# One-core transformer block: attention of all sequences first, then the experts on rows that the chip sorts by expert

### What is the reference?

```python
h = einsum('bsd,bdh->bsh', x, W[cat_ids]) + b[cat_ids]
x = x + attention(h)                 # 16 heads of 8, low-rank scores of rank 32, causal softmax
y = x
du = zX*lap_x(y) + zY*lap_y(y) + zR*y*(1.0 - y)
logits = du @ Wg                     # 8 experts
top_vals, top_idx = top_k(logits, 2)
weights = softmax(top_vals) placed at top_idx
for e in range(8):
    u, v = du @ W1[e], du @ W2[e]    # 128 -> 256
    out += ((u * sigmoid(u) * v) @ W3[e]) * weights[..., e]
x = x + out
```

### What was edited?

The interleaving is gone. One loop over steps runs all 32 attention groups; the end of each pair (projection, stencil, expert scores) is spread over the steps that follow its last group. Once two pairs have their two chosen experts per token (1,024 rows), matmuls with a triangle and with ones count each row's rank in its expert, VectorE works out the row number, and eight indirect DMAs from GpSimd scatter the rows to DRAM, sorted by expert, each expert's part filled up to blocks of 128 rows: 15 blocks always suffice. The experts of the blocks are read into TensorE's registers. Each block is fetched, transposed, split, multiplied by the weights of its one expert, transposed again, multiplied by W3, and scattered by an indirect DMA to its tokens' places in DRAM. There are two rounds of 15 blocks, one for each half of the batch; the results of a round are fetched, added to the residual and stored. The blocks of the first round start at the step behind the last attention group. Both sorted arrays in DRAM are filled with empty rows beforehand.

```diff
-    SLOTS = 2 * E
     GROUPS = 2 * QR
+    ALL = GROUPS * PAIRS
+    ROUNDS = 2
+    BLOCKS = 2 * (B // ROUNDS) + E - 1
+    ROWS = 128 * BLOCKS
+    TOKENS = T * B // ROUNDS
+    WIDE = D + 2
+    FIRST = ALL + 1
+    STEPS = FIRST + ROUNDS * BLOCKS + 4
...
+        def tail_step(S, ahead):
+            n = S - GROUPS - ahead
+            return n // GROUPS if n >= 0 and n % GROUPS == 0 and n // GROUPS < PAIRS else None
+        def block_at(n):
+            return n if 0 <= n < ROUNDS * BLOCKS else None
...
+        sorted_in = [nc.dram_tensor(f"sorted_in{r}", [ROWS, WIDE], F32).ap() for r in range(ROUNDS)]
+        token_out = [nc.dram_tensor(f"token_out{r}", [2 * TOKENS + ROWS, D], F32).ap() for r in range(ROUNDS)]
...
+            def fetch_blocks(r, i):
+                first, end = chunk_slots(i)
+                if r:
+                    for j in range(4):
+                        if y_out_count(end - 1, j):
+                            sp.wait_ge(y_out[j], y_out_count(end - 1, j))
+                sp.dma_start(block_in[:, first:end, :],
+                             sorted_in[r][128 * first:128 * end].rearrange("(n s) w -> s n w", s=128))\
+                  .then_inc(block_got[i], 16)
+            def fetch_results(r):
+                for j in range(4):
+                    sp.wait_ge(y_out[j], y_out_count(BLOCKS * (r + 1) - 1, j))
+                if r:
+                    sp.wait_ge(out_done, 32)
+                for q in range(2):
+                    for k in range(2):
+                        first = TOKENS * k + 2 * T * q
+                        sp.dma_start(y_back[:, q, :, k, :],
+                                     token_out[r][first:first + 2 * T].rearrange("(b t) d -> t b d", b=2))\
+                          .then_inc(y_in[q], 16)
+            def store(r):
+                for q in range(2):
+                    p = 2 * r + q
+                    sp.wait_ge(both_sum[q], r + 1)
+                    sp.dma_start(out[2 * p:2 * p + 2].rearrange("b t d -> t b d"), y_back[:, q, :, 0, :])\
+                      .then_inc(out_done, 16)
...
+            for r in range(ROUNDS):
+                sp.dma_start(sorted_in[r].rearrange("(s n) w -> s n w", n=BLOCKS), block_in[:, :, :])\
+                  .then_inc(fill_out, 16)
             through_dram(2)
...
+            sp.wait_ge(fill_out, 16 * ROUNDS)
+            sp.wait_ge(scattered[0], 16 * 8)
+            for i in range(4):
+                fetch_blocks(0, i)
+            sp.wait_ge(scattered[1], 16 * 8)
+            for i in range(4):
+                fetch_blocks(1, i)
+            fetch_results(0)
+            store(0)
+            fetch_results(1)
+            store(1)
+            sp.wait_ge(out_done, 16 * PAIRS)
...
+            def scatter_tokens(r, j):
+                if j == 0:
+                    pool.wait_ge(row_done, r + 1)
+                    pool.wait_ge(du_twice, 2 * r + 2)
+                    pool.wait_ge(gate2_done, 4 * r + 4)
+                    pool.wait_ge(fill_out, 16 * ROUNDS)
+                pool.indirect_dma_start(
+                    out=sorted_in[r], out_offset=bass.IndirectOffsetOnAxis(ap=row_u[:, r, j:j + 1], axis=0),
+                    in_=rows[:, 2 * r + j // 4, j // 2 % 2, j % 2, :], in_offset=None).then_inc(scattered[r], 16)
+            def scatter_results(n):
+                r, i = n // BLOCKS, n % BLOCKS
+                pool.wait_ge(y_cp, n + 1)
+                pool.indirect_dma_start(
+                    out=token_out[r],
+                    out_offset=bass.IndirectOffsetOnAxis(ap=block_in[:, i, D + 1:D + 2].bitcast(U32), axis=0),
+                    in_=y_rows[:, n % 4, :], in_offset=None).then_inc(y_out[n % 4], 16)
...
+            for S in range(GROUPS + 4, STEPS + 1):
...
+                p = tail_step(S, 4)
+                if p:
+                    repeat_du(p)
+                for half in range(2):
+                    p = tail_step(S, 9 + half)
+                    if p is not None and p % 2:
+                        for j in range(4 * half, 4 * half + 4):
+                            scatter_tokens(p // 2, j)
+                n = block_at(S - FIRST - 3)
+                if n is not None:
+                    scatter_results(n)
+                for i in range(4):
+                    if S == FIRST + BLOCKS + 7 + i:
+                        add_results(0, i // 2, i % 2)
...
+            def round_block(n):
+                act.wait_ge(xb_tr, n + 1)
+                if n >= 3:
+                    act.wait_ge(uv_done, n - 2)
...
+            def copy_hidden(n):
+                act.wait_ge(hid_tr, n + 1)
+                if n >= 2:
+                    act.wait_ge(y_mm, n - 1)
+                nc.scalar.activation(hiddenT[:, n % 2, :, :], hidden_bank().rearrange("h (c t) -> h c t", c=2),
+                                     ACT.Copy).then_inc(hid_cp, 1)
+            def copy_y(n):
+                act.wait_ge(y_mm, n + 1)
+                if n >= 4:
+                    act.wait_ge(y_out[n % 4], 16 * (n // 4))
+                nc.scalar.activation(y_rows[:, n % 4, :], y_bank(n), ACT.Copy).then_inc(y_cp, 1)
...
+            def place_tokens(r):
...
+                dve.wait_ge(rank_mm, r + 1)
+                nc.vector.tensor_tensor(more[:, :, :], spread(ps_o[:, 8 * E:9 * E]), full_f[:, :, :], ALU.is_gt)\
+                    .then_inc(more_done, 1)
...
+                dve.wait_ge(place_done, r + 1)
+                nc.vector.tensor_tensor(place_own[:, :, :], place[:, :, :],
+                                        chosen[:, 2 * r:2 * r + 2, :, :].rearrange("t p j e -> t (p j) e"),
+                                        ALU.mult).then_inc(own_done, 1)
+                dve.wait_ge(own_done, r + 1)
+                with nc.allow_low_precision(reason="sums of whole numbers below 2048, exact in float32"):
+                    nc.vector.tensor_reduce(row_u[:, r, :], place_own[:, :, :], AX, ALU.add).then_inc(row_done, 1)
+                    dve.wait_ge(passed_done, r + 1)
+                    nc.vector.tensor_reduce(expert_of[:, r, :], passed[:, :, :], AX, ALU.add).then_inc(expert_done, 1)
...
+            def block_rest(n):
+                dve.wait_ge(x_hi_done, n + 1)
+                if n >= 3:
+                    dve.wait_ge(uv_done, n - 2)
+                nc.vector.tensor_tensor(x_lo[:, n % 3, :], x_bank(n), x_hi[:, n % 3, :].bitcast(F32), ALU.subtract)\
+                    .then_inc(x_lo_done, 1)
...
+            def gate_hidden(n):
+                dve.wait_ge(silu_done, n + 1)
+                if n >= 3:
+                    dve.wait_ge(hid_tr, n - 2)
+                nc.vector.scalar_tensor_tensor(hidden[:, n % 3, :], silu_u[:, n % 2, :],
+                                               block_in[:, n % BLOCKS, D:D + 1], ps_uv[n % 2][:, HID:2 * HID],
+                                               ALU.mult, ALU.mult).then_inc(hid_done, 1)
...
+            def rank_tokens(r):
+                if r == 0:
+                    pe.wait_ge(c_route, 2)
+                pe.wait_ge(chosen_done, 2 * r + 2)
+                each = chosen[:, 2 * r:2 * r + 2, :, :].rearrange("t p j e -> t (p j) e")
+                mm(ps_o[:, 0:8 * E], before_b[:, :], each, start=True, stop=False, skip_group_check=True)
+                for j in range(8):
+                    last = mm(ps_o[:, E * (j + 1):9 * E], ones_b[:, :], each[:, j:j + 1, :].to_broadcast([T, 8 - j, E]),
+                              start=False, stop=j == 7, skip_group_check=True)
+                last.then_inc(rank_mm, 1)
+            def transpose_block(n):
+                r, i = n // BLOCKS, n % BLOCKS
+                pe.wait_ge(block_got[chunk_of(i)], 16 * (r + 1))
+                if n >= 2:
+                    pe.wait_ge(x_lo_done, n - 1)
+                else:
+                    pe.wait_ge(exp_done, ALL - 1 + n)
+                nc.tensor.transpose(x_bank(n), block_in[:, i, 0:D], ident[:, :]).then_inc(xb_tr, 1)
+            def expert_up(n, e):
+                pe.wait_ge(x_hi_done, n + 1)
+                pe.wait_ge(x_lo_done, n + 1)
+                if n >= 2:
+                    pe.wait_ge(hid_done, n - 1)
+                w_hi = w12_hi[:, :, bass.ds(e, 1), :]
+                w_lo = w12_lo[:, :, bass.ds(e, 1), :]
+                mm(ps_uv[n % 2][:, :], x_hi[:, n % 3, :], w_hi, start=True, stop=False)
+                mm(ps_uv[n % 2][:, :], x_lo[:, n % 3, :], w_hi, start=False, stop=False)
+                mm(ps_uv[n % 2][:, :], x_hi[:, n % 3, :], w_lo, start=False, stop=True).then_inc(uv_done, 1)
+            def transpose_hidden(n):
+                pe.wait_ge(hid_done, n + 1)
+                if n >= 1:
+                    pe.wait_ge(hid_cp, n)
+                else:
+                    pe.wait_ge(pT_cp, ALL)
+                for c in range(2):
+                    last = nc.tensor.transpose(hidden_bank()[:, 128 * c:128 * c + 128],
```

(246 more changed lines are left out.)

648 lines of the change are left out of this document (248 added, 400 removed).

### What did one profiled run look like?

The page is one execution under the profiler, slowest core; times in us unless marked ns, Lnnn a source line. Parts: engine busy times, 40 slices in busy tenths (PEclk is TensorE's granted clock), DMA queues, the critical chain, the costliest instruction groups (busy, mean ns, idle before and its releaser), DMA issues.

```text
span 163.6 us, 3937 instructions
## 1 busy us (share of the span) xinstructions
PE 151.8 (93%) x1313; PEld 126.7 (77%) x1313; DVE 130.4 (80%) x386; ACT 95.6 (58%) x370; POOL 35.9 (22%) x74
## 2 busy tenths in 40 slices
PE   6997799986979999999999999999999999999972
PEld 6774454543668888888988888888888999989972
DVE  3549997899967778779897787798977789888983
ACT  0305698876787777766587777665877533323220
POOL 7923794276121100022010000320100031010000
PEclk9999999999999999999999999999999999999999
DMA  3779769636813750000010000000100000010001
GB/s 95 199 130 359 216 165 204 187 93 148 182 42 82 174 120 2 4 0 0 6 32 0 6 0 0 4 0 0 36 2 2 4 0 0 0 34 4 0 0 32
DMA packets 11214, 10.49 MB, mean 64 GB/s; under 512 B 1514, under 2 KB 10218, under 8 KB 10762
## 3 DMA queue, kind: packets, MB, share of 16 engines
q1 hardware_dynamic: 9722, 9.70, 22.9%
q0 software_dynamic: 320, 0.12, 1.1%
q10 hardware_dynamic: 1152, 0.43, 1.0%
HBM read 8.15 MB, written 2.10 MB: 63 GB/s over the span
## 4 chain that ended last, share of the span: by engine, by line
PE 78%; DVE 13%; issue 3%; DMA 2%; ACT 1%; POOL 1%; DVEq 0%; POOLq 0%; ACTq 0%
PE ps_y L1203 18%; PE ps_uv L1189 10%; PE ps_uv L1190 8%; PE ps_t L1131 8%; PE ps_uv L1191 7%; PE ps_m L1145 5%; PE ps_s L1112 4%; DVE k_head L703 3%; PE ps_s L1119 3%; PE ps_s L1114 2%; DVE probsT L690 2%; DMA cond_b_sb<-in_L_cond_b_dram 2%; DVE neg_max L681 1%; PE ps_uv L1067 1%; PE ps_s L1158 1%
## 5 line engine op out<-in xcount | busy, mean ns | idle before, releaser
L543 ACT ACTIVATE probs<-ps_s,neg_max 128x128 f32<-128x128 f32 x128 | 45.1, 371 | 5.4 <-DVE neg_max L681 4.9
L1189 PE MATMUL ps_uv<-duT_hi,w_hi 128*128 128x256 f32 x104 | 34.1, 328 | 0.0
L1203 PE MATMUL ps_y<-w_sb,hidden 128*128 128x128 f32 x208 | 32.8, 281 | 0.3 <-DVE acc L851 0.3
L828 DVE SCALAR_TENSOR_TENSOR silu_u<-tanh_u,ps_uv 128x256 f32<-128x256 f32 x48 | 20.1, 420 | 14.9 <-ACT tanh_u L575 14.2
L575 ACT ACTIVATE tanh_u<-ps_uv 128x256 f32<-128x256 f32 x52 | 20.1, 387 | 16.7 <-PE ps_uv L1191 15.1
L1190 PE MATMUL ps_uv<-duT_lo,w_hi 128*128 128x256 f32 x104 | 29.2, 281 | 0.0
L1191 PE MATMUL ps_uv<-duT_hi,w_lo 128*128 128x256 f32 x104 | 29.2, 280 | 0.0
L1203 PEld LDWEIGHTS ps_y<-w_sb,hidden 128*128 128x128 f32 x208 | 27.3, 191 | 0.7 <-issue 0.5
L543 ACT ACTIVATION_READ_ACCUMULATOR probs<-ps_s,neg_max 128x1 f32 x128 | 26.9, 211 | 0.0
L554 ACT ACTIVATE probsT<-ps_t 128x512 f32<-128x512 f32 x24 | 14.4, 599 | 17.7 <-PE ps_t L1131 17.7
L1189 PEld LDWEIGHTS ps_uv<-duT_hi,w_hi 128*128 128x128 f32 x104 | 19.6, 188 | 3.8 <-issue 3.6
(11 more groups left out here) (180 smaller groups left out, 251.5 us busy)
## 6 DMA issues: line engine op xcount, KB each, us to landing
w_nat<-in_L_ffn_W_dram SPq DMA_DIRECT2D x2, 1024.0 KB, 7.0
stacks<-q_trip SPq DMA_DIRECT2D x9, 192.0 KB
stacks<-k_trip SPq DMA_DIRECT2D x9, 192.0 KB
k_trip<-qk_parts SPq DMA_DIRECT2D x15, 64.0 KB, 2.1
q_trip<-qk_parts SPq DMA_DIRECT2D x9, 64.0 KB, 2.1
x_nat<-in_x_dram SPq DMA_DIRECT2D x2, 256.0 KB, 3.6
out_dram<-result SPq DMA_DIRECT2D x4, 128.0 KB, 1.8
cond_w_sb<-in_L_cond_W_dram SPq DMA_DIRECT2D x6, 64.0 KB, 3.2
```

The lines of the kernel that those rows point to most:

```text
L543: last = nc.scalar.activation(probs[:, g % 2, c, :], ps_s[g % 2][:, T * c:T * c + T], ACT.Exp, bias=neg_max[:, g % 2, c:c + 1], accum_out= ...
L828: nc.vector.scalar_tensor_tensor(silu_of(f, s), tanh_u[:, s % 2, :], 1.0, uv_bank(f, s)[:, 0:2 * T], ALU.add, ALU.mult).then_inc(silu_done, 1)
L1189: mm(into, w_hi, duT_hi[:, :], start=True, stop=False)
L1203: last = mm(ps_y[e % 2][:, D * b:D * b + D], hidden_of(f, s)[:, b, :], w3_sb[:, e, c, :], start=c == 0 and b == 0, stop=c == 1, skip_group ...
```

### What were the times without the change?

| of the profiled execution | before |
|---|---|
| its own time / its span | 165.31 us / 163.6 us |
| TensorE busy (matmul) | 151.8 us (93%) |
| VectorE busy | 130.4 us (80%) |
| ScalarE busy | 95.6 us (58%) |
| GpSimd busy | 35.9 us (22%) |
| share of the chain that ended last: TensorE, VectorE, DMA | 78%, 13%, 2% |
| granted TensorE clock, share of full speed | 1.00 |
| 50 to 130 us: TensorE busy | 80.00 of 80.00 us |

### What happened to the run time?

Change in run time: +25.3%.

The changed kernel takes 207.74 us (median of 4 runs, 206.23 to 209.04) against 165.76 us before: ratio 1.253, 95% interval 1.2415 to 1.2651. It is slower by 42 us, where 157 us was forecast, and outside the range of 144 to 174 us.

What follows compares the result with a forecast made beforehand. The prediction took TensorE to bound the kernel where the change acts. Attention to 87 us, 48 us of blocks, 10 us between rounds and 10 us of tail made 155 us of span; 2 us more gave 157 us, range 144 to 174.

Steps and rivals of the forecast that it cites:

- attention: Attention phase: from 36.8 us the remaining 24 groups at 2.1 us each, ending near 87 us.
- 30 blocks of 1.6 us: Expert blocks on TensorE: 30 blocks in place of 64 slots, 1.6 us each (1.45 to 2.0), 48 us.
- 10 us between the rounds: Between the two rounds of blocks: last two pairs routed only after attention, GpSimd issuing eight token scatters, about 10 us.
- 10 us at the end: Tail after the blocks: last scatter, fetch, two sums and store, about 10 us.
- The strongest case for the other side: GpSimd's 46 scatters, over 1.5 us each, pace blocks to 2.0 us; gap 18 us, end near 177 us; slower: 0.31.
- 2.1 us per group: Attention groups: VectorE's row maximum, most probability copies and pairs' ends, estimated at 2.0 to 2.3 us per group.

### Why was the prediction wrong?

The forecast was 157 us, faster, by a sum of four terms up to the span's 155 us: attention, 30 blocks of 1.6 us, 10 us between the rounds, 10 us at the end. The halved expert work came as forecast. The sum had no term for the register loads, which stop TensorE once in each round and stand in the diff, it undersized the scatters, and it had attention too short.

| | forecast | changed kernel | one load per round, plain DMAs |
|---|---|---|---|
| attention ends | 87 us | 105.5 us | 98 us |
| stop before the first block | none | 9.2 us | none |
| first product of a block to the last matmul, with the gap between rounds | 58 us | 78.4 us | 59.2 us |
| from the last matmul to the end of the span | 10 us | 14.2 us | 9.3 us |
| span | 155 us | 207.3 us | 166.5 us |

**The main cause: 30 register loads in TensorE's queue and 46 indirect scatters in GpSimd's.** TensorE reads the experts of a round, 15 numbers, in a row before the round's first product. TensorE stood still for 9.2 us before round one and 7.9 us before round two; nothing behind the reads in its queue is issued, and from 106 to 114 us no engine of the core is busy at all. The reads have no rows of their own; 9.2 us over 15 makes 0.61 us each, an estimate. With one read per round, and its expert used for all 15 blocks, the kernel took 187.4 us, 20.3 less. With the 46 scatters alone replaced by plain DMAs of the same bytes, rows left unsorted, it took 190.7 us (188.75 and 192.65), 17 less; with both, 168.1 us, where before had 165.3. So these two are 39.6 of the 42 us lost, and they add up. Against the forecast of 157 us, 11 us are left then, and they are attention's: it ended at 98 us where 87 was forecast. The Trainium skill, "DMA: Bandwidth & Descriptors", section "Latency and other measured facts", gives about 600 ns as the floor of a tensor_load. The 0.61 us here would agree, but no run shows that a read of a register from SBUF is that operation.

**The step that failed first: the register loads were left out.** The prediction counted what a block does on TensorE, matmuls and transposes, and 1.6 us for it was near: at full clock blocks mostly stood 1.46 to 1.48 us apart. It had no term for the loads, though they were quoted in the diff, in the queue of the engine that it named as the bound. That they hurt is a matter of place: with the same 30 loads spread, one behind each block's first products, the kernel took 190.8 us, 17 us less than in a row, and blocks stood 0.19 us further apart than with one read per round.

**The scatters were mis-sized, in the sum and in the case against it.** The strongest case for the other side had a scatter at over 1.5 us, pacing the blocks, and 177 us in all; a scatter measured 1.26 us from one start to the next, but 46 of them in a queue in order cost more than their own pace. Eight held back GpSimd's part of the third pair's diffusion, on which VectorE, and then attention, waited 5.28 us; with plain DMAs attention took 63.6 us from the second pair on, where it took 68.9 with the scatters. The second round's eight took 11 us of the queue (133.6 to 144.7 us) with one result between them, and TensorE waited 7.0 us for the rows. At the end the last matmul was over at 193.1 us, and its result, copied by 193.4 us, stood behind a row of scatters and began to move at 195.8 us. That queue had fallen behind since 182 us, where GpSimd's four sums of round one's results stand between the scatters and put them 1.9 us apart, with blocks 1.5 us apart. The sum had 10 us each for the gap and the tail, where the tail measured 14.2 us with the scatters and 9.3 without, and nothing for attention.

**Attention was mis-sized, and that part is not explained.** The forecast had 2.1 us per group from the busy time of VectorE; from 36.6 to 105.5 us it took 2.9, and 2.6 with both causes removed (36.7 to 98.1 us). The estimate took the busiest engine for the pace, but no engine was busy all the time: from 60 to 84 us TensorE was for 20.1 us, ScalarE for 17.0 and VectorE for 16.7. The reading that fits is that the engines hand a group round and wait for each other in turn, and that expert slots filled those waits before, when TensorE was busy for 80.00 of 80.00 us; no run shows it by itself. Giving back full clock with filler work ended attention no sooner (106 us), and taking each pair's diffusion a step later gave nothing (170.7 against 168.1 us). Which hand-over sets the pace stays open.

**What the low clock cost is not settled.** TensorE ran at 1.00 before and 0.832 on average after. Filled with idle transposes it had 1.00 from 60 to 114 us, and the kernel still took 208.2 us; that shows that this filler work wins nothing, and no more, since the transposes take TensorE's time themselves. Behind the register loads the cost can be read: the first two blocks of round two took 5.3 us at 0.52 and 2.95 us at 1.00 with the filler. In attention the numbers differ. It ended at 105.5 us with 0.88 from 60 to 84 us and at 105.9 us with 0.78 (loads spread), but with the scatters replaced 3.6 us sooner at 0.99 than at 0.86. Ten runs of the kernel with both causes removed went from 164.6 us at 0.947 to 170.4 us at 0.898; which of the two brings the other, no run shows.

What was right: 30 blocks in place of 64 slots take less TensorE time (140.8 us busy after, 151.8 before, at a lower clock), and the overlap is what pays for it. Without loads and scatters the change only comes out even, at 1.001 of the time before: what the experts save, attention without slots between its groups loses.

### What carries over to other kernels?

Price what an engine's queue does between its computing instructions: a register load of some 0.6 us looks like nothing in a listing, and 15 in a row stopped the core for 9.2 us. Put such loads one at a time behind work that is already issued. And before leaving out half the work on the engine that bounds a kernel, ask what that work was hiding: here the groups of the last three pairs, whose waits the experts had filled, took 61 to 69 us when they stood alone.

### What did the runs show of the hardware?

- TensorE goes on with issued matmuls while its queue reads registers: 75 transposes ran during 15 loads, in 9.99 us.
- A load that cost about 0.6 us in a row of 15 cost 0.19 us per block with issued matmuls ahead of it.
- An indirect scatter of 128 rows occupies GpSimd for 0.96 us and the next starts 0.30 us later, whether rows have 520 or 512 bytes; it lands 2.3 to 2.4 us after its issue.
- At a granted clock of 0.5 the first of a block's up products took 0.79 us, at 1.00 it took 0.48.
